# Gathers with two row buffers, a bias added in 32 pieces, and TensorE's loop written out

## The diff under test

`xt` gets two halves, used by turns, each with a semaphore of its own. GpSimd's gather of tile i waits for the turn of tile i - 2 and no longer for that of tile i - 1. The bias is added in 32 pieces of 128x256, one behind each of the gathers 4 to 35, and no longer in eight of 128x1024 behind the gathers 4 to 11. TensorE's program is no loop of 69 trips any more: its instructions are written out for every tile.

```diff
--- before.py
+++ after.py
@@ -1496,7 +1496,7 @@
         def bank(name, shape):
             return ctx.enter_context(nc.psum_tensor(name, shape, F32))
 
-        xt = sb("xt4", [P, D])
+        xt = sb("xt4", [P, 2, D])
         xT = sb("xT4", [P, C, P])
         gl = sb("gl", [P, HID])
         hid = sb("hid", [P, HID])
@@ -1513,8 +1513,9 @@
         htp = bank("htp", [P, FT, P])
         yp = bank("yp", [P, 512])
 
-        xs_loaded, tx_done, xT_ready, g_done, gelu_ready, hid_ready = (
-            sem(n) for n in ("xs_loaded", "tx_done", "xT4_ready", "g_done", "gelu_ready", "hid_ready"))
+        xs_loaded = [sem("xs_loaded0"), sem("xs_loaded1")]
+        tx_done, xT_ready, g_done, gelu_ready, hid_ready = (
+            sem(n) for n in ("tx_done", "xT4_ready", "g_done", "gelu_ready", "hid_ready"))
         ht_done, hidT_ready, y_done, y_copied, ys_out = (sem(n) for n in ("ht_done", "hidT_ready", "y4_done", "y4_copied", "ys_out"))
         next_in = sem("next_in")
         d_in, z_ready, z_out, cf_step, b_in, b_added = (sem(n) for n in ("d_in", "zed_ready", "z_out", "cf_step", "bbk_in", "bbk_added"))
@@ -1563,15 +1564,14 @@
 
                 pool.wait_ge(b_in, 16)
                 for i in range(NS):
-                    if i:
-                        pool.wait_ge(tx_done, i)
+                    if i >= 2:
+                        pool.wait_ge(tx_done, i - 1)
                     nc.gpsimd.indirect_dma_start(
-                        out=xt[:, :], out_offset=None, in_=T["xs"], in_offset=bass.IndirectOffsetOnAxis(ap=token_of[:, i:i + 1], axis=0),
-                        bounds_check=B * N - 1, oob_is_err=False).then_inc(xs_loaded, 16)
-                    if 4 <= i < 4 + B:
-                        own = y_all[:, (i - 4) * J:(i - 3) * J, :]
-                        nc.gpsimd.tensor_tensor(own, own, mid_dim(bbk[:, :], J), ALU.add).then_inc(b_added, 1)
-                pool.wait_ge(b_added, B)
+                        out=xt[:, i % 2, :], out_offset=None, in_=T["xs"], in_offset=bass.IndirectOffsetOnAxis(ap=token_of[:, i:i + 1], axis=0),
+                        bounds_check=B * N - 1, oob_is_err=False).then_inc(xs_loaded[i % 2], 16)
+                    if 4 <= i < 4 + NT:
+                        nc.gpsimd.tensor_tensor(y_all[:, i - 4, :], y_all[:, i - 4, :], bbk[:, :], ALU.add).then_inc(b_added, 1)
+                pool.wait_ge(b_added, NT)
 
             @block.scalar
             def _(act):
@@ -1611,9 +1611,9 @@
                 M = nc.tensor.matmul
 
                 def turn_in(i):
-                    pe.wait_ge(xs_loaded, i * 16 + 16)
+                    pe.wait_ge(xs_loaded[i % 2], i // 2 * 16 + 16)
                     for c in range(C):
-                        mm = nc.tensor.transpose(txp[:, c, :], xt[:, c * P:(c + 1) * P], ident[:, :])
+                        mm = nc.tensor.transpose(txp[:, c, :], xt[:, i % 2, c * P:(c + 1) * P], ident[:, :])
                     mm.then_inc(tx_done, 1)
 
                 def turn_hidden(i):
@@ -1647,7 +1647,7 @@
                 pe.sem_inc(hidT_ready, 1)
                 gates(0, expert(0))
                 turn_in(1)
-                with pe.Fori(0, NS - 2) as k:
+                for k in range(NS - 2):
                     e, e_next = expert(k), expert(k + 1)
                     turn_hidden(k)
                     gates(k + 1, e_next)
```

## What the kernel has to compute

```python
# experts of layer 2: x is (8, 512, 256), HID = 512, E = 8, K = 2
gate0 = jnp.einsum('bld,ehd->bleh', x, gating_w[:, 0])
gate1 = jnp.einsum('bld,ehd->bleh', x, gating_w[:, 1])
act = jax.nn.gelu(gate0) * gate1
out = jnp.einsum('bleh,ehd,ble->bld', act, linear_w, combine)

# continued fraction of layer 2's attention, forward and backward, 512 tokens long
def step(c, di):
    a = di - 1.0 / c
    return (a, a)
...
x = x + bk_features @ w_bk + b_bk      # b_bk is the bias that GpSimd adds here
```

## Where the time went without the edit

| what | us |
| --- | --- |
| median of 3 runs | 2353.51 |
| the profiled execution's own time | 2354.83 |
| its span in the profile | 2353.1 |
| TensorE's first turn of rows in the stage, start | 1206.9 |
| TensorE's last product of the stage (L1639), start | 1653.0 |
| TensorE busy from 1223 to 1295 us (granted clock 0.90) | 54.00 of 72.00 |
| TensorE busy from 1295 to 1440 us (granted clock 0.99) | 145.00 of 145.00 |
| TensorE's wait for VectorE's `hid` (L1624), 4 times | 18.0 |
| one step of the scan on VectorE, start to start | 0.62 |
| VectorE's product (L1677), one | 0.69 |
| GpSimd's addition of the bias, 128x1024 (L1573), one of 8 | 2.35 |
| a GpSimd multiplication of 128x256 in a later stage (L1864), one | 0.72 |
| a gather of rows (L1568), from issue to landing, median | 2.8 |

### One profiled run, no edit

How to read it: one execution, slowest core, us unless ns; L and a number is a source line. 1 busy time by engine, 2 the same in 40 slices (tenths; PEclk the granted TensorE clock), 3 DMA queues, 4 the chain that set the end, 5 groups by cost and what they waited for, 6 DMA issues and landing times. The chain is left out here.

```text
span 2353.1 us, 29173 instructions
## 1 busy us (share of the span) xinstructions
PE 2051.2 (87%) x8892; PEld 1138.5 (48%) x8893; DVE 1334.6 (57%) x4082; ACT 780.0 (33%) x1391; POOL 399.3 (17%) x361
## 2 busy tenths in 40 slices
PE   6875789999999999975357999999589999999997
PEld 3453434454444444434334666666235565556556
DVE  3331455655646556456768888775255455555453
ACT  2210154444444545441121333333212223323322
POOL 1023000000000000142143111111213223222220
PEclk8665999999999999985578999999799999999998
DMA  4324423332323313127220111111200010101010
GB/s 146 116 76 154 128 78 103 82 116 62 109 85 96 119 59 104 48 61 289 70 62 29 40 45 45 47 47 43 78 14 23 23 41 19 36 27 37 18 36 27
DMA packets 106441, 167.12 MB, mean 71 GB/s; under 512 B 21225, under 2 KB 65359, under 8 KB 106200
## 3 DMA queue, kind: packets, MB, share of 16 engines
q1 hardware_dynamic: 87048, 114.56, 15.3%
q0 software_dynamic: 15056, 46.98, 6.5%
q10 hardware_dynamic: 4224, 4.19, 0.6%
HBM read 108.08 MB, written 57.16 MB: 70 GB/s over the span
## 5 line engine op out<-in xcount | busy, mean ns | idle before, releaser
L989 DVE TENSOR_REDUCE nm<-MX 128x2 f32<-128x1024 f32 x256 | 312.7, 1222 | 282.6 <-PE MX L871 282.1
L787 ACT ACTIVATE PT<-EX 128x512 f32<-128x512 f32 x512 | 277.6, 596 | 97.2 <-PE EX L859 94.7
L1631 PE MATMUL gp<-gate,xT 128*128 x568 | 264.0, 609 | 0.6 <-ACT xT L1581 0.6
L2109 DVE TENSOR_TENSOR pm<-S,wd 128x512 f32<-128x512 f32 (+3 forms) x256 | 113.6, 485 | 157.5 <-PE S L1976 157.2
L1631 PEld LDWEIGHTS gp<-gate,xT 128*128 128x128 f32 x568 | 105.9, 197 | 107.9 <-issue 107.9
L884 PE MATMUL AV<-PT,V 128*32 128x512 f32 x1024 | 140.1, 621 | 0.6 <-ACT OT L822 0.6
L859 PE MATMUL EX<-Qs,Ks 50*128 50x512 f32 x512 | 131.3, 510 | 9.1 <-ACT PT L787 4.6
L859 PEld LDWEIGHTS EX<-Qs,Ks 50*128 50x128 f32 x512 | 48.9, 188 | 184.1 <-issue 90.7
L1639 PE MATMUL yp<-lin,hidT 128*128 x568 | 134.5, 380 | 0.8 <-ACT hidT L1598 0.8
L919 PE MATMUL WB<-xeT,W 128*128 128x512 f32 x256 | 128.7, 636 | 5.1 <-DVEq L1012 4.3
L871 PE MATMUL MX<-Ks,Qs 48*128 48x512 f32 x512 | 116.9, 451 | 17.9 <-DVE nm L989 17.7
(11 more groups left out here) (369 smaller groups left out, 3427.0 us busy)
## 6 DMA issues: line engine op xcount, KB each, us to landing
W<-in_W POOLq DMA_DIRECT2D x16, 1024.0 KB, 7.6
scratch_parts<-parts SPq DMA_DIRECT2D x32, 512.0 KB, 3.8
Qs<-scratch_parts SPq DMA_DIRECT2D x192, 64.0 KB, 2.2
Ks<-scratch_parts SPq DMA_DIRECT2D x192, 64.0 KB, 2.2
scratch_ys<-ysb SPq DMA_DIRECT2D x71, 128.0 KB, 1.7
gate<-in_gate SPq DMA_DIRECT2D x16, 512.0 KB, 12.4
x_all<-in_x SPq DMA_DIRECT2D x8, 512.0 KB, 6.0
scratch_xnT<-xnTc SPq DMA_DIRECT2D x8, 512.0 KB, 5.8
```

What stands on the lines that cost most here:

```text
L787: A(PT[:, t % 2, 2 * p + e, :], EX[:, (4 * t + 2 * p + e) % 3, :], ACT.Exp).then_inc(e_done, 1)
L989: v.tensor_reduce(nm[:, g % 2, :, s], MX[:, :, :], AX.X, ALU.max, negate=True).then_inc(max_taken, 1)
L1631: mm = M(gp[:, g, :], xT[:, c, :], gate[:, c, ds(e, 1), g * HID:(g + 1) * HID].squeeze(1), start=(c == 0), stop=(c == C - 1))
L2109: V.tensor_tensor(pm[:, t % 2, e, 0:n], S[:, (2 * t + e) % 3, 0:n], weights(b, c), ALU.mult).then_inc(p_ready, 1)
```

## Expected

TensorE was taken to set the pace at 5.82 us a tile, with VectorE close behind. The 26.6 us lost before, less 12 us still lost, gave a gain of about 14 us: 2340 us, range 2331 to 2350 us.

## Timing with the edit

Change in run time: -1.2%.

The changed kernel takes 2326.86 us (median of 4 runs, 2325.24 to 2329.96) against 2351.98 us for the kernel before (4 runs, 2349.51 to 2356.46). The ratio is 0.9882, 95% interval 0.9857 to 0.9907: 25 us faster.

A forecast was written before the change was run, and what follows sets the result against it.

The forecast's parts named there:

- What sets the pace, and that the stage is on the path: Stage from about 1206 to 1655 us: TensorE sets 5.82 us a tile, and what the stage gains the kernel gains.
- The loss before: Tiles from 1225.94 to 1299.07 us: eight additions of 2.35 us each delay VectorE by 2.9 us; 26.6 us lost.
- How long a short addition holds VectorE: Tiles with the 32 additions of 128x256: each holds VectorE's scan about 1.25 us (0.72 and 0.55 us); 12 us lost.
- That a product that reads PSUM is not held: VectorE's product beside an addition runs unheld: two pm products take 1.01 us, the SBUF-only ones behind them 2.65 us.
- The clock: TensorE in the tiles with short additions: idle under 1 us at a time, so its clock should stay up.
- The second buffer and the written-out program: Gathers and TensorE's loop in the stage: the buffer gives under 1 us, writing out the loop nothing.
- a product that slips into a long hold: Tiles with additions: hold from 1.6 to 2.85 us after the turn; a late product falls inside; periods 5.99 and 6.42 us.

## Review

### Why the prediction was right in direction and too small

The main cause of the measured outcome: VectorE, which has only 0.25 us to spare in a tile of 5.82 us, was held by GpSimd's bias additions (a step of its scan that runs beside one takes longer), and the short ones hold it so briefly that TensorE hardly waits. In all, the eight long additions delayed VectorE by 23.2 us and the 32 short ones by 14.1 us, spread so that about 0.25 us of it is won back in each of 32 tiles. With the short additions alone, on one row buffer and with TensorE's loop kept, the kernel took 2327.78 us against 2353.56 us; the changed kernel took 2326.86 us against 2351.98 us. In the traces the loss to additions fell from 26.6 us to 6.6 us, and without additions it is 0.00 us.

- **What sets the pace, and that the stage is on the path: right.** The prediction said that TensorE needs 5.82 us a tile and that what the stage gains the kernel gains. The stage became 21.7 us shorter (444.4 to 422.7 us from its first turn to the start of its last eight output products) and the whole 25 us.
- **The loss before: right.** It put 26.6 us down to eight additions of 2.35 us, each of which delays a VectorE step by 2.9 us. With the additions taken out of the changed kernel, all tiles took 5.82 us, as the tiles outside those eight did in the kernel before, so there is no other loss in that stretch. The waits add up to 18.0 us, four of 4.5 us, and most of the rest is slow products behind them.
- **How long a short addition holds VectorE: this step failed.** The prediction took the addition's 0.72 us and the 0.55 us by which a long hold exceeds its addition, 1.25 us in one piece. The addition did take 0.74 us. But the delays were 0.26 us in one tile and 0.61 us in the next: a step that begins 0.44 us ahead of the addition is released when it starts, the reciprocal beside it runs at its usual 0.15 us, and only the next step waits, to the addition's end. What was read off the long ones holds at 128x1024 (2.9 us) and nearly so at 128x512 (1.65 to 1.84 us against 1.27 + 0.55 = 1.82 us), not at 128x256. So the loss was 6.6 us where the forecast had 12 us: 5.4 us, the largest term of the miss. By itself it would have brought the forecast of 2340 us to about 2335 us. The other terms are 1.7 us at the start of the stage (given as under 1 us and left out of the sum), 3.2 us outside it, 1.5 us by which the kernel before was faster in four runs (2351.98 us) than in the three that the forecast began from (2353.51 us), and about 1 us of rounding.
- **That a product that reads PSUM is not held: right as far as the traces go.** The prediction read it off a later stage, where it set two products against four operations (1.01 and 2.65 us, each a sum). Singly, the two products took 0.55 and 0.54 us beside an addition, which is their usual 0.55 us; of the four operations only the first was held, 1.87 us, and the next took 0.41 us. In the changed kernel all products keep 0.69 us, also those that run in the 0.7 us ahead of an addition, where a step of the scan is held; none of this stage's products ran beside an addition itself. In every second tile the product covers the 0.7 us ahead of the addition, which is why that tile pays 0.26 us and not 0.61 us. VectorE's own work is 5.57 us (the 5.84 us from one product to the next less the delay); with the delays it is 5.83 and 6.18 us, and the periods measured are 5.85 and 6.20 us. The prediction had 5.99 and 6.42 us, the same alternation with the hold too long. The picture of a product that slips into a long hold did not bear out, though: with 16 additions of 128x512 the scan steps ahead of the product were caught, the product had to wait behind them, and 28.4 us were lost.
- **The clock: right.** The prediction expected it to stay up with TensorE idle under 1 us at a time. It was 1.00 (2.4 GHz) over the 32 tiles with additions, against 0.88 over the eight before, where each idle stretch of 4.5 us was followed by slow products (eight gate products took 4.7 to 6.0 us in place of 3.60 us).
- **The second buffer and the written-out program: nearly right.** Given as under 1 us together, they go with a start of the stage that is 1.7 us shorter. Of this, 1.1 us lies in its second and third period (5.64 and 6.21 us before, 4.97 and 5.82 us in all six kernels that have both changes); the first period took anything from 6.36 to 7.17 us in those six, against 7.13 us, so the rest may be scatter. With those two changes alone, and the eight long additions kept, the stretch with the additions lost 27.5 us, about as before, and the kernel took 2348.43 us against 2353.56 us. Which of the two makes the 1.1 us wasn't tried; in the traces TensorE waited 0.46 us for the second gather before, and not in the changed kernel.
- **Outside the stage** the two profiled executions differ by another 3.2 us, 1.5 us ahead of it and 1.7 us behind. The first turn lies between 1198 and 1210 us in eight traces in which nothing ahead of it differs, so this is probably scatter, but it belongs to the 25 us, and its cause is not shown. With the short additions alone the median also fell by more, 25.8 us, than the 20.0 us that its trace shows in the stage.

The Trainium skill, in "SBUF — State Buffer", section "Who interferes with whom", says that a VectorE instruction with two SBUF inputs contends with a GpSimd instruction that reads SBUF, and one with at most one SBUF input and outside the two-port modes does not. The traces agree: the scan's steps with two SBUF inputs were held, the reciprocal (0.15 us beside an addition) and the product (0.69 us), whose second input lies in PSUM, never. The same section of the Trainium skill calls the shared ports an exclusive lock, and gives them to the one that issues first for the whole instruction. The additions of 512 and 1024 elements agree in that they held a step to their end (by 1.65 to 1.85 and by 2.9 us), though by the recorded starts the step had begun 0.55 to 0.78 us before them. At 256 elements a waiting step was let through at the addition's start, so there the traces differ from it, and the measurement decides.

What stays open: why a step that begins up to 0.78 us before the addition's recorded start is held, what lets it through at 256 elements, and where between 256 and 512 this ends.

### What to carry to other kernels

When GpSimd work runs beside a VectorE chain that has little time to spare, add up what all VectorE operations beside it take above their usual time: that is the delay, and against the slack of one tile it tells what TensorE will wait. Cut the GpSimd work into pieces whose delay is near that slack and give each tile one. Cutting half-way gained nothing here: 16 pieces that delayed VectorE by about 1.75 us each lost 28.4 us in one trace, eight of 2.9 us lost 26.6 and 27.5 us in two, and 32 of 0.26 or 0.61 us lost 6.6 us. A cost taken from a long operation is no measure for a short one; look for the short one itself beside the same neighbour.

### What the runs showed of the hardware that was not expected

- A GpSimd addition of 128x256 holds VectorE's two-input SBUF steps in two short parts (0.34 us about its start and 0.27 us to its end, or the second alone where the product runs first) with a gap between them, and one of 128x512 in one part of 1.65 to 1.84 us. That is three to seven times the delay for 1.7 times the length (0.74 and 1.27 us).
- The shape of the access did not matter at this length: 128x256 as one row or as four rows of 64 gave the same delays and the same loss, 6.6 and 6.5 us.
- A wait of TensorE of 1.8 us, once in 25 us of work, left the clock untouched: the eight gate products behind it took their 3.60 us. So did waits of 2.18 us with 16 additions of 128x512. Waits of 2.23 and 2.80 us brought those products to 4.9 to 5.3 us, and waits of 4.5 to 5.1 us to between 4.6 and 6.0 us.
